# A two-layer graph network on one core: products a unit ahead, pass rows from a table, the first layer after the first message group

**Trace summary.** One profiled execution on the slowest core, in us unless ns is written; L12 is line 12 of the kernel. 1 busy time (PEld: TensorE's weight loads), 2 busy tenths in 40 slices (PEclk: granted clock), 3 DMA queues, 4 the chain that ended last, 5 costly groups with the idle time before them and its releaser, 6 DMA issues.

```text
span 4894.2 us, 78582 instructions
## 1 busy us (share of the span) xinstructions
PE 4398.3 (90%) x24436; PEld 3373.3 (69%) x24436; DVE 3580.9 (73%) x8638; ACT 1943.8 (40%) x2320; POOL 3609.5 (74%) x3477
## 2 busy tenths in 40 slices
PE   6988898898899998889999999999799999999996
PEld 5877787787788887756666666666466666566664
DVE  5565655565656665578888888888588888888886
ACT  1122211121211211255556565655355555555552
POOL 7777777776777777277777777777377777777774
PEclk9965655555655565599999999999899999999998
DMA  4656665554556665655556555556455555555552
GB/s 89 66 85 69 82 73 72 76 83 66 77 69 80 84 81 83 107 129 121 134 123 135 127 127 122 137 128 153 122 118 123 125 130 119 124 122 130 120 127 67
DMA packets 602850, 514.92 MB, mean 105 GB/s; under 512 B 328689, under 2 KB 511666, under 8 KB 602018
## 3 DMA queue, kind: packets, MB, share of 16 engines
q1 hardware_dynamic: 491586, 340.56, 31.3%
q0 software_dynamic: 110944, 170.63, 24.8%
HBM read 449.97 MB, written 60.89 MB: 104 GB/s over the span
## 4 chain that ended last, share of the span: by engine, by line
POOL 47%; PE 30%; issue 16%; DVE 2%; ACT 2%; another core or an unknown queue 2%; DMA 1%; POOLq 0%; SPq 0%; ACTq 0%; DVEq 0%
POOL b_ring L1417 32%; POOL b_ring L1397 9%; PE b_ps L1497 9%; PE b_ps L1508 8%; POOL b_x_ring L1427 6%; PE b_ps L1594 4%; PE b_ps L1488 2%; PE b_ps L1522 1%; PE b_ps L1472 1%; PE b_ps L1611 1%; PE b_ps L1457 1%; ACT b_hT L1823 1%; PE b_ps L1512 1%; PE b_ps L1459 1%
## 5 line engine op out<-in xcount | busy, mean ns | idle before, releaser
L1417 POOL DMA_INDIRECT b_ring<-b_m_tab,b_src_idx x1568 | 1757.2, 1121 | 624.6 <-issue 562.1
L1594 PE MATMUL b_ps<-b_a_sb,b_m_sb 128*96 128x512 bf16 x8232 | 1904.1, 384 | 96.5 <-DVE b_acc L2273 89.4
L1397 POOL DMA_INDIRECT b_ring<-x_rows,b_src_idx x1563 | 1501.0, 960 | 498.3 <-issue 468.4
L1594 PEld LDWEIGHTS b_ps<-b_a_sb,b_m_sb 128*96 128x96 bf16 x8232 | 1003.7, 125 | 802.2 <-DVE b_acc L2273 117.9
L2273 DVE TENSOR_TENSOR b_acc<-b_ps,b_acc 96x512 f32<-96x512 f32 x1316 | 899.9, 684 | 233.9 <-PE b_ps L1594 182.4
L1497 PEld LDWEIGHTS b_ps<-b_w2a_sb,b_hT 97*128 97x128 f32 x3126 | 658.3, 307 | 373.8 <-issue 254.5
L1497 PE MATMUL b_ps<-b_w2a_sb,b_hT 97*128 97x96 f32 x3126 | 726.3, 403 | 200.0 <-ACT b_hT L1823 126.9
L1874 ACT ACTIVATE b_a_sb<-b_low_in,b_minus_low 128x2048 bf16<-128x2048 bf16 (+1 forms) x364 | 690.3, 1896 | 87.6 <-PE b_ps L1594 78.4
L1508 PE MATMUL b_ps<-b_ring,b_hot 128*128 128x96 f32 x3126 | 702.1, 396 | 3.1 <-issue 2.9
L1876 ACT ACTIVATE b_a_sb<-b_a_sb,b_one_col 128x2048 bf16<-128x2048 bf16 (+1 forms) x364 | 693.0, 1904 | 11.9
L1508 PEld LDWEIGHTS b_ps<-b_ring,b_hot 128*128 128x128 f32 x3126 | 661.4, 308 | 5.0 <-issue 4.8
(11 more groups left out here) (181 smaller groups left out, 3860.1 us busy)
## 6 DMA issues: line engine op xcount, KB each, us to landing
b_low_in<-b_low_tab SPq DMA_DIRECT2D x336, 512.0 KB
b_ea_sb<-b_ea SPq DMA_DIRECT2D x112, 256.0 KB
b_ring<-b_m_tab,b_src_idx POOLq DMA_INDIRECT x1568, 3.5
b_ring<-x_rows,b_src_idx POOLq DMA_INDIRECT x1563
b_agg<-b_agg_tab SPq DMA_DIRECT2D x42, 336.0 KB
b_m_tab<-b_m_out SPq DMA_DIRECT2D x28, 504.0 KB, 3.0
b_agg_tab<-b_rows_out SPq DMA_DIRECT2D x224, 48.0 KB
b_m_tab<-b_m_sb SPq DMA_DIRECT2D x28, 336.0 KB
```

Of the source, the lines that this page charges most:

```text
L1397: pool.indirect_dma_start(ring[:, s, t, :], None, x_rows, bass.IndirectOffsetOnAxis(src_idx[:, s, t:t + 1], 0)).then_inc(gathered0[s][t // ...
L1417: pool.indirect_dma_start(ring[:, u, t, :], None, m_tab[ph - 1], bass.IndirectOffsetOnAxis(src_idx[:, u, t:t + 1], 0)).then_inc(gathered1[ ...
L1594: mm = nc.tensor.matmul(ps_cell[cell_bank(cell)][0:D, :].rearrange("p (s n) -> p s n", s=ND), m3_sb[:, j, part3, :], a_sb[:, g % ABUF, h, ...
```

**Timings so far.**

| | before |
|---|---|
| median of 3 runs | 4861.6 us (4853.56 to 4886.42) |
| the profiled execution: its time, its span | 4896.0 us, 4894.2 us |
| TensorE matmul busy | 4398.3 us (90%) |
| VectorE busy | 3580.9 us (73%) |
| ScalarE busy | 1943.8 us (40%) |
| GpSimd busy | 3609.5 us (74%) |
| sum phase, 0 to 2060 us: TensorE, GpSimd busy; granted clock | 1804.5 us, 1502.3 us; 0.62 |
| before 2100 us: GpSimd's gathers waiting for the summing products (L1512) | 26.7 us in 25 waits |
| before 2100 us: TensorE's second-layer products (L1497) waiting for ScalarE's hT (L1823) | 126.9 us in 93 waits |
| chain of waits, by engine | GpSimd 47%, TensorE 30%, issue 16% |

**Task.**

```python
# layer 0: edge-weighted sum
h   = relu(edge_attr @ W1.T + b1); w = h @ W2.T + b2
agg = segment_sum(w * x[src], dst)
x   = layernorm(x + relu(x @ Ws.T + bs + agg @ Wn.T + bn))
# layer 1: two max-pooling layers
def pool_layer(x, Wp, bp, Ws, Wn, b):
    m   = relu(x @ Wp + bp)
    agg = segment_max(m[src], dst)          # 0 where a node has no edge
    return x @ Ws + agg @ Wn + b
g = l2norm(relu(pool_layer(x, ...1)))
g = l2norm(pool_layer(g, ...2))
out = layernorm(x + g)
```

**Patch.** In the max phases each unit's slot in the programs of TensorE, ScalarE and VectorE now holds the dense products, masks and cells of the unit after it. Of the 13 chunks of a turn, chunks 2, 5, 8 and 11 have their far mask made by ScalarE. The rows by which the scan is multiplied (`passes`) are turned once, stored in a table in DRAM, and loaded for a whole turn by a broadcast DMA; `row`, `copy_row`, `pass_bc` and `keep_b` are gone. In the sum phase `hidden` of the next batch is issued after the first message group instead of the second, but for two of eight batches.

```diff
+def far_by_scalar(g):
+    return g % CHUNKS % 3 == 2
+def far_by_vector(g):
+    return sum(1 for i in range(g + 1) if not far_by_scalar(i))
...
+    def next_unit(J, u):
+        return (J, u + 1) if u < U else (J + 1, 0)
...
# SyncE
+        sp.wait_ge(pass_copied, 1)
+        sp.dma_start(pass_tab[:, :], pass_sb[:, :]).then_inc(pass_stored, 16)
...
-                    sp.wait_ge(far_made, g - LBUF + 1)
+                    sp.wait_ge(far_made, far_by_vector(g - LBUF))
...
+            def load_passes(J):
+                if J or ph == 2:
+                    sp.wait_ge(scanned, (J + turn) * U)
+                sp.dma_start(pass_in[:, :, :], pass_tab[J * K:J * K + U, :].unsqueeze(0).to_broadcast([D, U, P])).then_inc(pass_loaded, 16)
...
+                if u == 0:
+                    load_passes(J)
...
# TensorE, sum phase
-                    if g == 1 and not last:
+                    if g == (1 if k in (K_FIRST, K_THIRD) else 0) and not last:
...
+                        if is_int(b, 0):
+                            pe.wait_ge(h_copied, B_NG)
                         hidden(J, k + 1, b + 1)
...
# TensorE, max phases
-            def row(n, q):
-                pe.wait_ge(pass_ready, n + 1)
-                nc.tensor.matmul(ps_chain[0:D, ROW], pass_bc[:, q, :], ident[:, :], start=True, stop=True).then_inc(row_ready, 1)
+            def dense_ahead(J, u, part):
+                J1, u1 = next_unit(J, u)
+                if J1 < BT:
+                    dense(J1, u1, part)
...
-                if parts:
-                    dense(J, u, 0)
+                dense_ahead(J, u, 0)
                 if u:
                     extract(n - 1, b - 1, u - 1)
                 elif later:
                     x_turn(J - 1)
-                if parts:
-                    dense(J, u, 1)
+                dense_ahead(J, u, 1)
...
-                    row(n, u % 2)
...
# ScalarE
+                by_far = sum(1 for i in range(g) if far_by_scalar(i))
                 nc.scalar.activation(to, low_in[:, g % LBUF, :, 0:n], ACT.Abs, bias=minus_low[:, 0:1]).then_inc(distance_ready, 1)
-                act.wait_ge(distance_ready, g + 1)
+                if far_by_scalar(g):
+                    far = a_sb[:, g % ABUF, 1, :, 0:n]
+                    nc.scalar.activation(far, low_in[:, g % LBUF, :, 0:n], ACT.Abs, bias=minus_far[:, 0:1]).then_inc(distance_ready, 1)
+                    act.wait_ge(distance_ready, g + by_far + 2)
+                    nc.scalar.activation(far, far, ACT.Relu, bias=one_col[:, 0:1], scale=-1.0)
+                else:
+                    act.wait_ge(distance_ready, g + by_far + 1)
                 nc.scalar.activation(to, to, ACT.Relu, bias=one_col[:, 0:1], scale=-1.0).then_inc(near_made, 1)
...
-            def copy_row(n):
-                act.wait_ge(row_ready, n + 1)
-                nc.scalar.activation(pass_row[:, :], ps_chain[0:D, ROW], ACT.Copy).then_inc(row_copied, 1)
...
-                if not begun_before(J, u):
-                    near_masks(J, u, 0)
+                masks_ahead(J, u, 0)
...
# VectorE
-                    if cell == chunk_cells(g - ABUF)[-1] and g < 2 * BT * CHUNKS:
+                    if cell == chunk_cells(g - ABUF)[-1] and g < 2 * BT * CHUNKS and not far_by_scalar(g):
                         far_mask(g)
...
-                        v.scalar_tensor_tensor(ring[:, u, t, :], ring[:, u, t - 1, :], keep_b[:, u % 2, t:t + 1], ring[:, u, t, :],
+                        v.scalar_tensor_tensor(ring[:, u, t, :], ring[:, u, t - 1, :], keep[:, J * K + u, t:t + 1], ring[:, u, t, :],
                                                ALU.mult, ALU.max).then_inc(step_done, 1)
...
-                dve.wait_ge(row_copied, n + 1)
+                dve.wait_ge(pass_loaded, J * 16 + 16 * (turn + 1))
...
-                v.tensor_tensor_scan(held[:, q, 1:P + 1], pass_row[:, :], ps_chain[0:D, LAST], held[:, q, 0:1],
+                v.tensor_tensor_scan(held[:, q, 1:P + 1], pass_in[:, u, :], ps_chain[0:D, LAST], held[:, q, 0:1],
                                      ALU.mult, ALU.max).then_inc(scanned, 1)
...
-                    v.tensor_scalar(keep_b[:, q, :], tiles_of(keep, b), 0.0, None, ALU.add).then_inc(keep_copied, 1)
                     v.tensor_scalar(hot_head[:, q, :], iota1[:, :], head_rel[:, bass.ds(b, 1)], None, ALU.is_equal)
-                    v.tensor_scalar(pass_bc[:, q, :], ones[:, 0:D], passes[:, bass.ds(b, 1)], None, ALU.mult).then_inc(pass_ready, 1)
...
-                if not begun_before(J, u):
-                    cells(J, u, 0)
+                cells_ahead(J, u, 0)
```

More of the change, by code:

```diff
@@ L915, in build_by_batch @@
     low_tab = nc.dram_tensor("b_low_tab", (NX, CELLS * P), BF16).ap()
+    pass_tab = nc.dram_tensor("b_pass_tab", (BNB, P), BF16).ap()
     xidx_tab = nc.dram_tensor("b_xidx_tab", (P, NX * XT), I32).ap()
@@ L929, in build_by_batch @@
     goes_on = sb("goes_on", [P, BNB])
-    keep_b = sb("keep_b", [P, 2, BG])
     iota1 = sb("iota1", [P, P])
@@ L935, in build_by_batch @@
     minus_low = sb("minus_low", [P, 1])
+    minus_far = sb("minus_far", [P, 1])
     one_col = sb("one_col", [P, 1])
@@ L940, in build_by_batch @@
     hot_head = sb("hot_head", [P, 2, P])
-    pass_bc = sb("pass_bc", [P, 2, D])
-    pass_row = sb("pass_row", [D, P])
+    pass_in = sb("pass_in", [D, U, P], BF16)
     held = sb("held", [D, 2, P + 1])
@@ L1003, in build_by_batch @@
         prefix = sb("prefix", [P, 1], F32, early)
+        pass_sb = sb("pass_sb", [BNB, P], BF16, early)
         ones_g = sb("ones_g", [P, BG], F32, early)
@@ L1080, in build_by_batch @@
     edges_stored, place_split = sem("b_edges_stored"), sem("b_place_split")
-    hot_ready, pass_ready, keep_copied, step_done, extracted = (sem("b_hot_ready"), sem("b_pass_ready"), sem("b_keep_copied"),
+    hot_ready, step_done, extracted = (sem("b_hot_ready"),
                                                                 sem("b_step_done"), sem("b_extracted"))
@@ L1085, in build_by_batch @@
     held_moved = sem("b_held_moved")
-    row_ready, row_copied = sem("b_row_ready"), sem("b_row_copied")
+    pass_made, pass_T, pass_copied, pass_stored, pass_loaded = (sem("b_pass_made"), sem("b_pass_T"), sem("b_pass_copied"),
+                                                                sem("b_pass_stored"), sem("b_pass_loaded"))
     head_ready, head_copied = sem("b_head_ready"), sem("b_head_copied")
@@ L1109, in ms_banks @@
         return ps_ms_end if ph == 0 and is_int(j, BNC - 1) else ps_ms[ph]
-    def begun_before(J, u):
-        return is_int(J, 0) and u == 0
+    def next_unit(J, u):
+        return (J, u + 1) if u < U else (J + 1, 0)
     def straight(body, tail, n):
@@ L1368, in sync_program @@
                 sp.wait_ge(low_stored, 16 * NX)
+                sp.wait_ge(pass_stored, 16)
                 load_parts(0, len(M3_PARTS) - 2)
@@ L1587, in dense @@
                         pe.wait_ge(near_made, g + 1)
-                        pe.wait_ge(far_made, g + 1)
+                        pe.wait_ge(far_made, far_by_vector(g))
                     for h in range(2):
@@ L1597, in dense @@
                     mm.then_inc(cell_ready, 1)
-            def row(n, q):
-                pe.wait_ge(pass_ready, n + 1)
-                nc.tensor.matmul(ps_chain[0:D, ROW], pass_bc[:, q, :], ident[:, :], start=True, stop=True).then_inc(row_ready, 1)
+            def dense_ahead(J, u, part):
+                J1, u1 = next_unit(J, u)
+                if J1 < BT:
+                    dense(J1, u1, part)
             def extract(n, b, u):
                 pe.wait_ge(step_done, n * (BG - 1) + (BG - 1))
-                pe.wait_ge(row_copied, n + 1)
                 pe.transpose(ps_chain[0:D, LAST], ring[:, u, BG - 1, :], ident[:, :]).then_inc(last_T, 1)
@@ L1673, in body_max @@
                 b = J * K + u
-                parts = not begun_before(J, u)
-                if parts:
-                    dense(J, u, 0)
+                dense_ahead(J, u, 0)
                 if u:
@@ L1688, in body_max @@
                     sums_turned(J - 1)
-                if parts:
-                    dense(J, u, 2)
+                dense_ahead(J, u, 2)
                 if u:
@@ L1697, in body_max @@
                     nodes_turned(J - 1)
-                if parts:
-                    dense(J, u, 3)
+                dense_ahead(J, u, 3)
                 if u == 0 and later:
@@ L1746, in tensor_program @@
                 weight(0, 1)
+                pe.wait_ge(pass_made, 1)
+                pe.transpose(ps_sum[0:BNB, 0:P], passes[:, :], ident[:, :]).then_inc(pass_T, 1)
+                pe.wait_ge(pass_copied, 1)
                 turns(pe, body_sums, tail)
@@ L1884, in near_masks, with masks_ahead @@
                         near_mask(g)
+            def masks_ahead(J, u, part):
+                J1, u1 = next_unit(J, u)
+                if J1 < BT:
+                    near_masks(J1, u1, part)
             def copy_held(n):
@@ L1920, in body_max @@
```

(41 more changed lines are left out.)

**Estimate beforehand.** It took GpSimd's unbroken gathers to bound the max phases, TensorE close behind at 94%, and GpSimd to nearly fill the sum phase. Gains of 56 + 16 + 18 = 90 us gave 4772 us, between 4700 and 4845.

**After the run.** The kernel now needs 5.0% more time.

The changed kernel takes 5117.9 us in the median of 4 runs (5104.0 to 5144.8), the kernel before 4874.0 us (4853.6 to 4915.6): ratio 1.0496, with a 95% interval of 1.041 to 1.058. Ratios leave out executions that are over 1.5% above the fastest of their kernel, and so need not be the quotient of two medians. The profiled execution took 5120.0 us, with a span of 5118.2 us.

A forecast was written before the change was run, and what follows sets the result against it.

The forecast's parts named there:

- Running products a unit ahead shifts work without shrinking it; it tells only at each phase's end.: Ends of the max phases: last unit's products no longer stand beside the last gathers, a gain of some 8 us twice.
- 56 us, and it lies on the path, since GpSimd waits for nobody there.: Max-phase gathers: 112 far masks moved from VectorE to ScalarE give back 0.5 us each, shortening the total by 56 us.
- The strongest way to the other side, masks late on ScalarE, about 4980 us.: Max phases: 426 us more ScalarE passes make masks late, TensorE becomes the bound; slower by over 1% had chance 0.08.
- The earlier first layer, taken at 18 us.: Sum phase: it fills TensorE waits; GpSimd nearly fills that phase and waited only 26.7 us for TensorE; gain 18 us.
- The pass rows, "off the path".: Per batch: they give TensorE, ScalarE and VectorE some tenths of a microsecond, off the path, with no term in the sum.

**Why the prediction was wrong.**

The main cause: **two waits made a turn of TensorE, VectorE and ScalarE longer than a turn of GpSimd's gathers: one for loads that had not been moved along with the work, one for a small copy that stands behind ScalarE's masks.** After the change a turn took 106 us where it had taken 96 to 97, TensorE fell some 87 us behind the gathers until their buffers were full, and the kernel lost 120 us while gathering and 110 us behind the gathers of the two phases. TensorE's 56 waits for the copy, 218 us in all, end late for both reasons, and the matmuls right behind them ran at a lower granted clock (0.72 behind one wait of 5.95 us, 1.00 ahead of it): the same dense products were busy 2004.1 us instead of 1904.1. With the loads of the masks' inputs one unit earlier and TensorE's wait for the head copy moved behind the next products, and nothing else, it took 1.0085 (1.0051 to 1.0118) of the kernel before, instead of 1.0496, and the dense products were busy 1916.2 us. All ratios are to the kernel before on the same chip.

Point by point:

- *"Running products a unit ahead shifts work without shrinking it; it tells only at each phase's end."* This step failed most. The order of the engines moved, but SyncE's loads of the masks' inputs did not, and ScalarE and VectorE came to wait for them, 107 us together where it had been 16. With the far masks back on VectorE, the kernel took 1.0511 of before with these loads in their old place and 1.0230 with them a unit earlier. The 16 us expected as a gain at the ends, a figure worked out from no row, came with the wrong sign: 110 us were lost there.
- *"56 us, and it lies on the path, since GpSimd waits for nobody there."* The size, 0.5 us a mask, was near. With products in their own unit, moving 112 masks cut the gathers' busy time from 1748.2 to 1668.2 us, 0.71 us a mask; with the products ahead and the loads late from 1707.6 to 1658.2 us, 0.44; with the loads early (and the wait for the copy moved as well) from 1741.4 to 1699.0 us, 0.38. The path failed: GpSimd waited for nobody, but TensorE was busy 94% of a turn and had some 6 us of 96 to spare (an estimate from that share). Lighter gathers then only let GpSimd run further ahead. With products in their own unit the same move made the kernel slower, 1.0265 against 1.0058. Even with both waits mended the gathers' gain did not reach the total: the second max phase gathered in 37 us less, and 48 and 24 us more passed behind the gathers of the two phases.
- *The strongest way to the other side, masks late on ScalarE, about 4980 us.* The right engine, but not the right wait. No matmul of the dense products was seen to wait for a mask; what came late was the 0.23 us copy that stands behind them in ScalarE's order, and TensorE stood up to 8.0 us for it, at the end of a unit, where an operation had stood that the change removed. The forecast looked at how much ScalarE had to do, not at what stood behind it. The late loads were not thought of at all. The sum is not sound either: 2 us for each of 112 moved chunks is 224 us, which makes 5086 us and not 4980; that 5086 would be close to the measured 5118 is luck, since the masks by themselves cost 2.1 points, some 100 us.
- *The earlier first layer, taken at 18 us.* The sum phase ended at 2001 us before and at 2003 us after: nothing. It did what it was meant to, TensorE's waits for ScalarE's first-layer results fell from 126.9 to 16.1 us and GpSimd's waits for TensorE from 26.7 to 10.8 us, but GpSimd's 1501 us of gathers and 468 us of issue fill 1969 of the 2001 us. With only the pass table and this left of the change the ratio was 1.0058 (1.0016 to 1.010).
- *The pass rows, "off the path".* No gain from them can be seen in that same run, whose max phases took 2896 us against 2893. Off the path is where they were, but the wait that belonged to them was not, and it stayed behind.

The two costs are not to be added: over the 1.0058 of the kernel with both taken back, the moved masks alone cost 2.1 points and working ahead alone 4.5, both together 4.4. A late load and a late head copy overlap in the same wait, and a full buffer hides which of them filled it; the last is argued, no run shows it.

Still open: with all far masks on VectorE, working ahead costs 1.7 points even with its loads on time. In that kernel the lag of TensorE behind the gathers grew to 85 us in the first max phase and stayed at 21 to 25 us in the second until its last turn; the waits that do it are spread (TensorE for VectorE's maxima 147.6 us, against 92.4 with both parts undone), and no run took one of them away alone. The kernel at 1.0085, with its lag of 84 us in the first max phase, has 147.1 us of the same waits, so they do not settle it. Nor was the moved wait run without the earlier loads, or with the masks on VectorE. How much of the loss is the lower clock by itself no run separates.

**What to carry to other kernels.**

When work moves earlier in the programs of some engines, list everything that feeds it, the loads above all, and move those by as much; a queue that kept its place turns "ahead" into "just too late". When an operation is removed, look at the waits in front of it: one left behind still orders the engine. And before a gain on the pacing engine is counted, look at how many microseconds per turn the second engine has to spare; growing lag behind the gathers, read turn by turn, shows that it has none, well before buffers fill and the total shows it.

**What the runs showed of the hardware.**

**A far-mask pass of VectorE lengthens the gather beside it by up to its own length.** Such a pass takes 0.74 us (median of the 364 before). Moving 112 of them to ScalarE gave back 80.0, 49.4 and 42.4 us of the gathers' time in three pairs of kernels, 0.71, 0.44 and 0.38 us each; with the extra gathers of the fifth unit counted in, 0.71, 0.58 and 0.61. Read gather by gather in the timeline of the kernel before, the 357 of the max phases that a far mask overlaps took 1.55 us in the mean, the 1547 others 1.00. The Trainium skill, "SBUF — State Buffer", section "Who interferes with whom", says that `tensor_scalar` in a two-port mode takes a port pair that GpSimd shares, and that one of the two then fully blocks, while ScalarE waits on nobody. Up to the full length of a pass agrees with that; in which mode the pass ran no view shows. ScalarE's passes on the same data, 2.0 us each, lengthened no gathers that can be seen there: in the kernel before, gathers beside a ScalarE pass and no far mask took 1.01 us, those beside neither 0.99. In the other kernels the two are up to 0.11 us apart, with VectorE's other work not told apart.

**Short pauses of TensorE also cost clock.** The same 8232 dense matmuls were busy 1904.1 us before and 2004.1 us after, 100 us more, with the granted clock of the first steady stretch at 0.95 instead of 0.98; it is a mean over stretches at 2.4 GHz and at 1.2 GHz. Nearly all of it lies right behind the 56 waits for the copy, of 8.0 us at most: 830 matmuls there took 0.346 us each, the others 0.233. With the loads and the wait mended they were busy 1916.2 us. The Trainium skill, "TensorE: Matmul & The Clock Gate", section "What's actually happening", says that idleness lowers the clock to half and activity releases it; the traces agree in direction, with 0.72 behind a pause of 5.95 us and 1.00 before it. The sum of the pauses does not set the cost: with 268.2 us of idle time before them (all masks on VectorE) the matmuls were busy 1951.3 us, with 262.1 us (loads one unit earlier) 2000.1.
